# Near bias of eight attention heads: added to the scores by TensorE in three bf16 parts, instead of multiplied in by GpSimd

**Profile.** How to read it: one execution, slowest core, us unless ns; L and a number is a source line. 1 busy time by engine, 2 the same in 40 slices (tenths; PEclk the granted TensorE clock), 3 DMA queues, 4 the chain that set the end, 5 groups by cost and what they waited for, 6 DMA issues and landing times. The chain is left out here.

```text
span 1322.9 us, 23144 instructions
## 1 busy us (share of the span) xinstructions
PE 1112.4 (84%) x5355; PEld 632.4 (48%) x5356; DVE 812.3 (61%) x2078; ACT 586.7 (44%) x1475; POOL 720.9 (54%) x723
## 2 busy tenths in 40 slices
PE   4599467999887888787877799669999999999967
PEld 1355211333333333232323356458788888888722
DVE  4456377988877777787863145135555555555856
ACT  1345104667665656565556422134444444444400
POOL 0010003656589797979798856425555555555500
PEclk9889658999989889999998799879999999999979
DMA  6968994773928475674421394658555555555698
GB/s 148 178 240 275 226 110 81 86 115 50 123 67 172 75 152 99 121 133 107 100 84 69 119 422 136 218 179 278 169 170 164 168 168 167 163 172 163 226 378 351
DMA packets 121185, 219.03 MB, mean 166 GB/s; under 512 B 19529, under 2 KB 94880, under 8 KB 117940
## 3 DMA queue, kind: packets, MB, share of 16 engines
q1 hardware_dynamic: 96924, 157.36, 49.9%
q0 software_dynamic: 19968, 56.67, 12.1%
q10 hardware_dynamic: 4224, 4.19, 0.9%
HBM read 126.77 MB, written 95.56 MB: 168 GB/s over the span
## 5 line engine op out<-in xcount | busy, mean ns | idle before, releaser
L683 DVE TENSOR_REDUCE at_nm<-at_s 128x1 f32<-128x512 f32 x512 | 324.7, 683 | 109.3 <-PE at_s L1104 106.2
L1039 POOL TENSOR_TENSOR at_pr<-at_pr,weights 128x436 f32<-128x436 f32 (+1 forms) x256 | 286.0, 1120 | 133.5 <-ACT at_pr L931 128.7
L931 ACT ACTIVATE at_pr<-at_st 128x512 f32<-128x512 f32 x512 | 277.4, 597 | 180.6 <-PE at_st L1118 179.7
L1431 POOL DMA_INDIRECT y<-ex_y,ex_wi x224 | 220.4, 984 | 192.9 <-issue 112.3
L1523 PE MATMUL ex_up<-weights,ex_xT 128*128 x896 | 235.4, 385 | 5.7 <-issue 5.7
L1104 PE MATMUL at_s<-weights 96*128 96x512 bf16 x512 | 209.3, 414 | 29.0 <-PEq L227 16.8
L1054 POOL DMA_INDIRECT slots<-rt_rows,rt_slots x192 | 191.5, 998 | 52.8 <-issue 39.5
L1118 PE MATMUL at_st<-weights 111*128 111x512 bf16 x512 | 200.8, 402 | 12.2 <-DVE rt_carry L918 10.3
L1129 PE MATMUL at_o<-at_pr,at_vt 128*32 128x512 f32 x1024 | 144.0, 636 | 59.9 <-POOL at_pr L1039 59.5
L1523 PEld LDWEIGHTS ex_up<-weights,ex_xT 128*128 128x128 f32 x896 | 167.5, 191 | 41.7 <-issue 20.2
L1452 ACT ACTIVATE ex_sg<-ex_up 128x128 f32<-128x128 f32 x224 | 62.2, 278 | 210.3 <-PE ex_up L1523 210.3
(11 more groups left out here) (161 smaller groups left out, 1203.9 us busy)
## 6 DMA issues: line engine op xcount, KB each, us to landing
ex_x<-slots SPq DMA_DIRECT2D x224, 160.0 KB, 2.6
weights<-parts SPq DMA_DIRECT2D x192, 128.0 KB, 7.8
weights<-y SPq DMA_DIRECT2D x16, 1536.0 KB, 13.2
parts<-pr_parts SPq DMA_DIRECT2D x8, 1536.0 KB, 5.7
weights<-in_experts SPq DMA_DIRECT2D x8, 1536.0 KB, 19.7
slots<-rt_padrow SPq DMA_DIRECT2D x33, 160.0 KB, 1.8
pr_x<-in_x SPq DMA_DIRECT2D x8, 512.0 KB, 7.8
pr_cT<-in_ctxT SPq DMA_DIRECT2D x8, 512.0 KB, 7.9
```

Source lines behind the costliest of these rows:

```text
L683: v.reduce_max(nm[:, j:j + 1], sp_[j % 3][:, :], X, negate=True).then_inc(c["mx"].sem, 1)
L931: s.activation(pr[k % 4][:, j, :], st_[m % 3][:, :], ACT.Exp).then_inc(c["ex"].sem, 1)
L1039: g_.tensor_tensor(pr[k % 4][:, :, lo:hi], pr[k % 4][:, :, lo:hi], near[:, h_:h_ + 2, at:at + hi - lo], ALU.mult).then_inc(c["mul"].sem, 1)
L1431: g.indirect_dma_start(sc["y"], bass.IndirectOffsetOnAxis(ap=wi[u][:, 1:2].bitcast(U32), axis=0), y[u % YR][:, :], None, bounds_check=NY - ...
```

**Timings so far.**

- median of 3 runs: 1322.91 us (1319.72 to 1322.99)
- the profiled execution, its own time: 1324.66 us
- its span: 1322.9 us, mean granted TensorE clock 0.932
- busy, TensorE (PE): 1112.4 us, 84%
- busy, VectorE (DVE): 812.3 us, 61%
- busy, GpSimd (POOL): 720.9 us, 54%
- busy, ScalarE (ACT): 586.7 us, 44%
- weight loads (PEld, overlap PE): 632.4 us, 48%

**Task.**

```python
scores = jnp.einsum('bhsd,bhkd->bhsk', q, k)
rel = jnp.arange(K)[None, :] - jnp.arange(S)[:, None]
bias = rel_bias[_relative_position_bucket(rel)].transpose(2, 0, 1)[None]   # 16 heads, 32 buckets
attn = jax.nn.softmax(scores + bias, axis=-1)
out = jnp.einsum('bhsk,bhkd->bshd', attn, v).reshape(B, S, E)
x = x + out @ Wo
# then, of the layer norm of x: sigmoid gate, four of eight groups, six of 32 experts, weighted sum
x = x + routed + shared_out
```

**Change tried.** The sixteen heads are eight pairs; chunk k works on pair 2 * (k // 8) + k % 2. The odd pairs (`PE_PAIRS`), and with them all odd chunks, no longer go to GpSimd. Their near bias itself, not its exponential, is kept in three bf16 parts (`nearb`), and after each score tile TensorE adds them over the near band with three matmuls by the identity into the same bank before ScalarE reads it. The stored diagonals therefore hold the bias, not its exponential. At the start of attention the raw bands of the eight heads are loaded into the `pr` buffers and split (ScalarE copies, GpSimd subtracts), and ScalarE takes the exponential of the other eight heads' table. GpSimd multiplies in the even chunks alone. A batch's scatters are spread to 10 of its later and 14 of the next batch's earlier chunks (12 and 12 before), the shift of the norm moves from VectorE (one instruction) to GpSimd (two), some of VectorE's steps change their order, and three buffers get their own place.

```diff
@@ -28,12 +28,25 @@
+PE_PAIRS = (1, 3, 5, 7)
+POOL_PAIRS = tuple(i for i in range(H // 2) if i not in PE_PAIRS)
+HP, HB = 2 * len(POOL_PAIRS), 2 * len(PE_PAIRS)
+
+
+def runs(pairs_):
+    first = [i for i in pairs_ if i - 1 not in pairs_]
+    last = [i for i in pairs_ if i + 1 not in pairs_]
+    return [(2 * pairs_.index(i), 2 * i, 2 * (j - i + 1)) for i, j in zip(first, last)]
+
+
 BUCKETS = 32
 BUCKET_STARTS = [0, 1, 2, 3, 4, 5, 6, 7, 8, 12, 16, 23, 32, 46, 64, 91]
...
 NEAR_W = P + 2 * (FAR - 1)
 DIAG = NEAR_W + P - 1
+NEAR_DONE = 3 * len(PE_PAIRS) + len(POOL_PAIRS)
+TABLES = HP * NEAR_W + 3 * HB * NEAR_W // 2
@@ -44,6 +57,7 @@
 VW = 32
 CH = 2 * TB * 4
+ON_POOL = [2 * (k // 8) + k % 2 in POOL_PAIRS for k in range(CH)]
 NS = H * TB
...
@@ -189,9 +204,9 @@
         v.tensor_copy(self.krows16[:, :], self.krows32[:, :]).then_inc(dve, 1)
-    def exp_diagonals(self, s):
+    def diagonals_out(self, s):
         s.wait_ge(self.pe, 2)
-        s.activation(self.ediag[:, :], self.pd, ACT.Exp).then_inc(self.act, 1)
+        s.copy(self.ediag[:, :], self.pd).then_inc(self.act, 1)
     def products(self, t):
...
@@ -277,7 +292,8 @@
             sp.wait_ge(tables.out, 80)
-            sp.dma_start(near[:, :, :], sc["diag"][:, :, P - 1:P - 1 + NEAR_W].rearrange("h k j -> k h j")).then_inc(c["near_in"], 16)
+            for at_, h, width in runs(POOL_PAIRS):
+                sp.dma_start(near[:, at_:at_ + width, :], sc["diag"][h:h + width, :, P - 1:P - 1 + NEAR_W].rearrange("h k j -> k h j")).then_inc(c["near_in"], 16)
             step(B - 2, 0, True)
@@ -286,7 +302,7 @@
                 sp.dma_start(ks[ROW_MAX:KS, u, :, :], sc["krows"].rearrange("r (o s) -> r o s", o=1).to_broadcast([KS - ROW_MAX, H, S])).then_inc(c2["rows"], 16)
                 sp.dma_start(qs[ROW_FAR:KS, u, :, :], sc["far"].rearrange("p k h s -> (p k) h s")).then_inc(c2["rows"], 16)
-            sp.wait_ge(c["near_in"], 16)
+            sp.wait_ge(c["near_in"], 16 * len(runs(POOL_PAIRS)))
             for u in range(2):
                 sp.wait_ge(c["parts_out"][u].sem, c["parts_out"][u].value(B // 2 - 1))
...
@@ -485,8 +501,11 @@
 RT_CHOOSE = {28: 1, 30: 1, 31: 1}
 RT_CHOOSE_ON = {1: 2, 2: 1, 3: 1, 4: 2, 6: 1, 7: 1, 8: 2, 9: 1}
-RT_COUNT, RT_KEYS, RT_SCATTER = 16, (17, 18, 19), 20
-RT_FIRST = CH - RT_SCATTER
+RT_COUNT, RT_KEYS, RT_SCATTER = 16, (18, 19), 20
+RT_SCATTERS = [k for k in range(RT_SCATTER, CH) if k not in (23, 27)]
+RT_FIRST = len(RT_SCATTERS)
+RT_SCATTERS_ON = [k for k in range(17) if k not in (3, 8, 13)]
+assert RT_FIRST + len(RT_SCATTERS_ON) == TB * TOPK
...
@@ -544,11 +563,12 @@
         wo = sb("wo", [P, EC, E])
         vt = sb("vt", [P, TB, H, VW])
-        vc = spare[:, 0:TB * E].rearrange("p (g k w) -> p g k w", g=H // 4, k=TB)
+        vc = sb("vc", [P, H // 4, TB, 4 * D])
         pr = [sb(f"pr{i}", [P, 2, S]) for i in range(4)]
-        o_sb = [spare[:, TB * E + i * S:TB * E + (i + 1) * S] for i in range(2)]
+        o_sb = [sb(f"o_sb{i}", [P, S]) for i in range(2)]
+        raw = [b[:, :, :].rearrange("p j s -> p (j s)")[:, 0:2 * NEAR_W].rearrange("p (h w) -> p h w", h=2) for b in pr[0:len(PE_PAIRS)]]
         rc = sb("rc", [P, TB, 4])
-        on = spare[:, TB * E + 2 * S:2 * TB * E + 2 * S].rearrange("p (t e) -> p t e", e=E)
+        on = spare[:, 0:TB * E].rearrange("p (t e) -> p t e", e=E)
         onT = sb("onT", [P, EC, S])
         x1 = [sb(f"x1_{u}", [P, TB, E]) for u in range(2)]
@@ -624,6 +644,8 @@
                 sp.dma_start(sc["x1"][n], x1[n % 2][:, :, :]).then_inc(c["x1_out"].sem, 16)
+            for i, pair_ in enumerate(PE_PAIRS):
+                sp.dma_start(raw[i], sc["diag"][2 * pair_:2 * pair_ + 2, :, P - 1:P - 1 + NEAR_W].rearrange("h k j -> k h j")).then_inc(c["raw_in"], 16)
             sp.dma_start(wo[:, :, :], a["wo"].rearrange("(c p) e -> p c e", p=P)).then_inc(c["once"], 16)
             values_in(0)
@@ -715,7 +737,7 @@
             def stats(b, tiles_):
                 if tiles_.start == 0:
-                    v.wait_ge(r["rstd"].sem, r["rstd"].value(b - 1))
+                    v.wait_ge(r["shift"].sem, r["shift"].value(b - 1))
                 v.wait_ge(c["x1"].sem, c["x1"].value(b, tiles_.stop // 2))
                 for t in tiles_:
@@ -725,11 +747,6 @@
                 for t in range(TB):
                     v.bn_aggr(mv[:, t, :], st[:, t, :]).then_inc(r["stats"].sem, 1)
-
-            def shift(b):
-                v.wait_ge(r["rstd"].sem, r["rstd"].value(b))
-                v.wait_ge(r["xn"].sem, r["xn"].value(b - 1))
-                v.scalar_tensor_tensor(nmean[:, :], mv[:, :, 0], -1.0, rstd[:, :], ALU.mult, ALU.mult).then_inc(r["shift"].sem, 1)
             def gate_hidden(b, i):
@@ -854,11 +871,15 @@
                     if k == second_half_at(first)[0]:
                         split_max(n, 1)
+                    if n >= 2 and k == RT_COUNT + 1:
+                        choosing(n - 2, 2)
                     if not last:
                         for ahead, j in score_tiles(k, first):
                             row_max(n + ahead, j)
-                        if k == AT_MAX:
-                            split_max(n + 1, 0)
+                    if k - 1 in AT_O:
+                        divide(n, AT_O.index(k - 1))
+                    if not last and k == AT_MAX:
+                        split_max(n + 1, 0)
                     if n >= 1:
                         if k == AT_O_LAST + 1:
@@ -869,17 +890,13 @@
                         if k == RT_AGGR:
                             aggregate(n - 1)
-                        if k == RT_XN:
-                            shift(n - 1)
                         if k in RT_CHOOSE:
                             choosing(n - 1, RT_CHOOSE[k])
...
                             choosing(n - 2, RT_CHOOSE_ON[k])
                         if k in RT_KEYS:
-                            choosing(n - 2, 2 if k == RT_KEYS[-1] else 1)
-                    if k - 1 in AT_O:
-                        divide(n, AT_O.index(k - 1))
+                            choosing(n - 2, 1)
             def tail():
@@ -895,8 +912,6 @@
                         stats(B - 1, range(2, TB))
                         aggregate(B - 1)
-                    if k == TAIL_XN:
-                        shift(B - 1)
                     if k in TAIL_CHOOSE:
                         choosing(B - 1, min(TAIL_CHOOSE_STEPS, 14 - TAIL_CHOOSE_STEPS * TAIL_CHOOSE.index(k)))
@@ -1021,9 +1036,21 @@
                         shared_out(b, i)
+            def near_part(p):
+                for i in range(len(PE_PAIRS)):
+                    if p:
+                        s.wait_ge(c["near_rest"], (p - 1) * len(PE_PAIRS) + i + 1)
+                    s.copy(nearb[:, p, 2 * i:2 * i + 2, :], raw[i]).then_inc(c["near"], 1)
+
+            s.wait_ge(c["raw_in"], 16 * len(PE_PAIRS))
+            near_part(0)
+            for h_ in range(0, HP, 2):
+                s.activation(near[:, h_:h_ + 2, :], near[:, h_:h_ + 2, :], ACT.Exp).then_inc(c["near"], 1)
+            near_part(1)
             s.wait_ge(c["v_ones"], 2)
             for g in range(4):
                 v_out(0, g)
+            near_part(2)
             nmT_out(0, 0)
             for n in range(B):
@@ -1034,7 +1061,7 @@
                 g, kb, two = k // 8, k // 2 % TB, k % 2
                 lo, hi, at = near_range(kb)
-                h_ = 4 * g + 2 * two
+                h_ = 2 * POOL_PAIRS.index(2 * g + two)
                 g_.wait_ge(c["ex"].sem, c["ex"].value(n, 2 * k + 2))
                 g_.tensor_tensor(pr[k % 4][:, :, lo:hi], pr[k % 4][:, :, lo:hi], near[:, h_:h_ + 2, at:at + hi - lo],
@@ -1045,6 +1072,11 @@
                 g_.wait_ge(r["rstd"].sem, r["rstd"].value(b, 1))
                 g_.tensor_tensor(rstd[:, :], var[:, :], half[:, :], ALU.pow).then_inc(r["rstd"].sem, 1)
+                g_.wait_ge(r["xn"].sem, r["xn"].value(b - 1))
+                g_.tensor_scalar(nmean[:, :], mv[:, :, 0], -1.0, None, ALU.mult).then_inc(r["shift"].sem, 1)
+                g_.wait_ge(r["rstd"].sem, r["rstd"].value(b))
+                g_.wait_ge(r["shift"].sem, r["shift"].value(b, 1))
+                g_.tensor_tensor(nmean[:, :], nmean[:, :], rstd[:, :], ALU.mult).then_inc(r["shift"].sem, 1)
             def scatter(b, i):
@@ -1054,10 +1086,16 @@
                                       rows[b % 2][:, t, :], None).then_inc(r["scat"][b % 2].sem, 16)
+            def near_rest(p):
+                for i in range(len(PE_PAIRS)):
+                    g_.wait_ge(c["near"], i + 1 + p * (len(PE_PAIRS) + HP // 2))
+                    g_.tensor_tensor(raw[i], raw[i], nearb[:, p, 2 * i:2 * i + 2, :], ALU.subtract).then_inc(c["near_rest"], 1)
+
             init = r["init"]
             g_.memset(vt[:, :, :, D:VW], 0.0).then_inc(c["v_ones"], 1)
             g_.wait_ge(c["v_ones"], 1)
             g_.memset(vt[:, :, :, D:D + 1], 1.0).then_inc(c["v_ones"], 1)
+            near_rest(0)
             g_.memset(half[:, :], -0.5).then_inc(init, 1)
```

(56 more changed lines are left out.)

**Outcome.** Change in run time: +1.1%.

| | before | after |
|---|---|---|
| median | 1322.95 us | 1337.85 us (1336.9 to 1340.17, 4 runs) |
| ratio to before | | 1.0111, 95% interval 1.0081 to 1.014 |
| profiled span | 1322.9 us | 1334.5 us |
| TensorE, GpSimd busy | 1112.4, 720.9 us | 1175.5, 589.0 us |

The kernel became 1.1% slower, where a small gain was forecast. These are the costliest groups of the page of the changed kernel that answer to the earlier trace rows (line, engine, operation, count, busy us and mean ns, idle time before and its releaser), with the new matmuls.

What follows compares the result with a forecast made beforehand. GpSimd was taken to set the late batches before, TensorE every batch after; losses of 21, 3 and 2 us against gains of 16, 8 and 8 us gave -6 us: 1317 us, between 1294 and 1345.

Steps and rivals of the forecast that it cites:

- The step that failed: Attention, batches 3 to 6: GpSimd's pace of 70 us before gives way to TensorE's 67.5 us, gaining 4 x 4 = 16 us.
- batches 0 and 1: Attention's first two batches, already set by TensorE: the added matmuls lose 2 x 10.5 = 21 us.
- TensorE bounds the changed batches: Attention: 56.5 us a batch without scatters plus 11 us of new matmuls makes TensorE set every batch at 67.5 us.
- The price of the matmuls: TensorE in attention: 96 added bf16 matmuls a batch, 263 columns on average, about 0.115 us each, 11 us a batch.
- The rival that each matmul pays its weight load: TensorE in attention: 0.1 us weight load per short matmul, 75 us a batch, kernel 1365 us; slower given 0.31 overall.
- Batch 2: Attention's third batch, with half the scatters before the change: loses 3 us.
- The last batch: Batch 7, without row-by-key score matmuls (15 us less on TensorE): from GpSimd's 62 us to about 54, gaining 8 us.
- a steadier TensorE, the shift dropped from VectorE and shorter waits: Unplaced term of the sum: these together give back an estimated 8 us.
- The start: Before attention's first chunk: making the three parts on ScalarE and GpSimd mostly hides under row maxima, 2 us exposed.

**Why the forecast of a small gain was wrong.**

The forecast was 1317 us, 6 us less than before, with a small gain as the likeliest case. Measured were 1337.85 us, 1.1% slower. That lies inside the forecast's range of 1294 to 1345 us, but by luck: what made it slower is neither a term of the forecast nor one of its rivals.

**The main cause.** The change also moved the last scatter of a batch from behind chunk 11 to behind chunk 16. ScalarE's copy in chunk 19 of the next rows into the same buffer needs that scatter landed, and waited 9.6, 8.7, 9.1, 2.8 and 3.8 us for it in batches 3 to 7, 34.0 us in all. Being in order, ScalarE held up the exponentials, and TensorE with them. With nothing but the scatters put back at 12 and 12 chunks, the kernel took 1303.06 us: 34.8 us less, and 1.6% faster than the kernel before (ratio 0.9838, 0.9807 to 0.9868). So the rest of the change gains, and the places of the scatters lose more than it gains. That rest is the exchange of GpSimd's multiplications for TensorE's matmuls together with the shift moved to GpSimd, VectorE's new order and the three buffers; no run measured the exchange without these.

**The step that failed.** The forecast took batches 3 to 6 to be set by GpSimd's busy time before the change and by TensorE's after it, 67.5 us a batch, and so gave them a gain of 4 us each. It has no term for the spreading of the scatters, and so took it as free. Batches 3 to 5 took 77.8, 76.0 and 77.4 us; batch 6 took 68.5. ScalarE's wait for the last scatter stood in the place of that gain. The new place of the last scatter and the wait for it in the copy both stood in the code and were not set beside each other. At 2.7 us from issue to release, as with the loads of the stack out of the way, the wait would have been about 3 us; what made it 9 is that SyncE issues 12 loads of 128 KB from chunk 16 on. With only these loads put behind the next maxima, the kernel took 1313.06 us and these waits fell to about 3 us.

**The rest of the sum.** Without that failure the sum misses the other way: with the scatters put back, the kernel gained about 20 us and not 6. Batches 3 to 6 gained 22.5 us where 16 were forecast, since the kernel before took 72.9 us for each on average and not 71.5, and batches 0 and 1 lost 17.2 us where 21 were forecast.

**TensorE bounds the changed batches: right where ScalarE does not wait.** Batches 0, 1 and 2 took 66.3, 65.9 and 67.1 us where 67.5 was forecast, and with the scatters put back batches 2 to 6 all took 67.2 us. In such a batch TensorE is busy 66.3 of 67 us. In batch 4 of the changed kernel it is busy 68.3 of 76 us.

**The price of the matmuls.** The forecast took 0.115 us for each and 11 us a batch. In TensorE's timeline of the changed kernel three matmuls of 308 columns start 0.13 us apart (529.19 to 529.58 us), and the 96 of a batch take 10.9 us (0.113 us each):

```profile
529.19 0.56 PE L1164 MATMUL at_st<-weights,identb 128*128 128x308 bf16 x3
529.58 0.38 PE L1145 MATMUL at_s<-weights 96*128 96x512 bf16 x1
```

What they add to a batch is less, because there was slack: 8.4 and 8.2 us in batches 0 and 1 against the kernel before, and 7.0 us in a steady batch when they alone were left out.

**The rival that each matmul pays its weight load beside its columns** (1365 us) fell: 512 columns start 0.22 us apart and 308 columns 0.13 us, which leaves no room for a weight load of 98 ns beside the columns. Its price was also low by its own terms: 96 x 0.1 us on top of 67.5 is 77 us a batch, and the forecast said 75. The Trainium skill (TensorE: Matmul & The Clock Gate, "Step-by-step: what each phase is for") says that TensorE pulls the next weight load ahead of matmuls under way. The trace agrees: the load for the matmul at 529.32 us starts at 529.19 us, beside the matmul before it.

**Batch 2.** A loss of 3 us was forecast and 2.3 us were gained: the kernel before took 69.4 us there, not 64.5.

**The last batch and behind it.** A gain of 8 us was forecast for batch 7. It was 9.0 us, and 13.7 us with the scatters put back. From the last exponential to the end another 6.6 us were gained. The forecast had put 8 us down to a steadier TensorE, the shift dropped from VectorE and shorter waits, an estimate that no run isolates; that the 6.6 us come near it is luck. The diff leaves the experts' tiles and the combining pass alone, but this part also holds the end of the routing. It took 573.9 us before, 567.3 us in the changed kernel, 569.6 us with the scatters put back, and 573.6 us when the new matmuls were left out as well. The cause stays open.

**The start.** 2 us were forecast for making the three parts of the bias, and the first exponential came 4.6 us later. TensorE's transposes of the first maxima wait for ScalarE's last copy of a part:

```profile
186.00 0.48 PE L1217 MATMUL at_m<-identb,at_nmb 128*32 128x128 bf16 x3 [7.99 <-ACT weights L1043]
```

They started at 181.00 us before.

**What the spread alone does.** In the kernel before, the same spread made four waits, 22.7 us in all, and the time stayed at 1.0018 (0.9996 to 1.004). There the rest of batch 4 behind the copy ran 5.3 us faster, which took back most of the wait; GpSimd has two scatters fewer there, which is 2 us of it, and the rest is not explained. In the changed kernel the rest of a batch gets no faster behind a long wait (27.9 to 28.8 us in batches 3 to 5, 27.8 us with no wait), so the waits of about 9 us were paid in full. The shorter ones differ: 2.8 us of wait in batch 6 cost 1.3 us, and 3.8 us in batch 7 cost 4.7 us.

**What to carry to other kernels.**

When a change moves work to other places in an in-order schedule, look for who reuses the buffers of what was moved, and compare the issue of the last reader, its landing included, with the first writer. An engine's load says what a batch can take at best; a long wait of an in-order engine in the middle of the chain comes on top of it (8.8 to 10.6 us a batch here for waits of 8.7 to 9.6 us). A small DMA issued just behind a bulk load can land late, as here, and putting the bulk load behind can give back much of it: 24.8 us here, where moving the small ones back gave 34.8 us.

**What was not expected of the hardware.**

- A scatter of 128 rows issued with 12 loads in flight was released 8.3 us after its issue, and 2.7 us without them. In the first case none of its 48 packets moved for five microseconds in which 671 packets of the other queue did, although the two scatters before it had moved their 96 packets in the six microseconds before, among 788 of that queue.
- With the standstills of TensorE in batches 3 to 5 the granted clock fell from 2.4 to 1.2 GHz for a while: the mean is 0.93 and 0.96 of full speed in batches 3 and 4, and 1.00 in the same batches with the scatters put back. The stretches 412 to 489 and 489 to 565 us of the changed kernel, then one around the copy of batch 4 (TensorE had stood still from 531.5 to 538.4 us), which is at the lower level throughout:

```profile
412.00:489.00 77.00, 68.51 (x426) 32.47 (x425) 53.84 (x136) 44.07 (x84) 42.59 (x45) 0.93 0.57 112
489.00:565.00 76.00, 68.34 (x429) 32.66 (x428) 54.51 (x140) 44.58 (x85) 43.26 (x45) 0.96 0.58 116
...
536.00:541.00 5.00, 2.62 (x9) 1.61 (x10) 0.69 (x1) 3.86 (x8) 0.68 (x1) 0.50 0.04 10
```

  From the copy to the next batch's first exponential it was 28.7, 27.9 and 28.8 us in batches 3, 4 and 5. With the loads of the stack put behind the maxima, where waits of about 3 us stood ahead of the copy and the clock stayed at 1.00, it was 26.1 to 26.2 us. So an estimated 1.7 to 2.7 us of a batch's loss lie behind the wait; that they are the clock's is likely but not shown, as the two kernels differ in the length of the wait too. With the scatters put back, with no wait and at full clock, it was 27.8 us, so behind a short wait the batch catches up 1.7 us.
